# Two chunks per weight piece at the start, a ring of four for x, and half of w2 from f32 in a fused attention and expert kernel

### What is the reference?

```python
mod = (silu(c) @ wmod).reshape(8, 6, 1, -1)          # sa, ca, ga, sb, cb, gb
ga, gb = clamp_away_from_zero(ga), clamp_away_from_zero(gb)   # |.| >= 0.25
h = layernorm(x) * (1 + ca) + sa
# gated linear attention, 4 heads, key 256, value 512 per head
q, k, v = h @ Wq.T, h @ Wk.T, h @ Wv.T
g = log_sigmoid(h @ Wgk1.T @ Wgk2.T + bgk2) / 32      # per-channel log decay
S_t = diag(exp(g_t)) S_{t-1} + k_t v_t^T ; o_t = q_t^T S_t / 32
o = o * rsqrt(mean(o * o, per head) + 1e-5) * rms_w
x = x + ga * ((o * silu(h @ Wg.T)) @ Wout.T)
# mixture of 8 experts, two per token
h = layernorm(x) * (1 + cb) + sb
gate = top2_softmax(h @ router_w.T)
x = x + gb * sum_e gate[:, e] * (gelu(h @ w1[e]) @ w2[e])
```

### What does the change do?

Opening: x of four chunks is loaded ahead; chunks 0 and 1 are projected one after the other from each quarter of a weight (by output columns) as it lands, and their heads and states run in between. Chunk 2 is projected next, the pieces of wmod's middle half come through three buffers instead of five, and the out-projections of chunks 0 and 1 follow the value projection of chunk 3. From pass 3 the old loop is kept. x lies in a ring of four tiles, is loaded once per chunk (chunk 3 twice), and VectorE adds the residual of chunks 0, 1, 14 and 15, GpSimd that of the others. The last sixth of wmod is loaded and multiplied one piece per pass instead of at attention's end. The precast has 72 pieces, sorted by expert with a semaphore for each; of w2 only half is precast, and the other half is gathered from f32. Six tiles instead of four hold gathered rows; the A queue takes 21 of the 39 slots instead of 20.

```diff
-NQA = 20
+NQA = 21
-NPRE = 48
+NRG = 6
+MIDDLE = (1, 6, 2, 5, 3, 4)
...
-    w2b_d = nc.dram_tensor("w2b", [6144, 2048], BF16).ap()
+    w2b_d = nc.dram_tensor("w2b", [3072, 2048], BF16).ap()
+    w2f_d = w2m_d.rearrange("(r c) n -> r (c n)", c=2)
...
-        xln, o_xln = at("xln", 1024, F32)
-        xres, o_xres = at("xres", 1024, F32)
+        xring, o_x = at("xring", 4096, F32)
+        xs = [xring[:, s * 1024:(s + 1) * 1024] for s in range(4)]
...
             def _(sp):
+                def store_y(c):
+                    sp.wait_ge(x1, 2 * c + 2)
+                    sp.dma_start(out=y_d[c * 128:(c + 1) * 128, :], in_=xs[c % 4]).then_inc(d_y[c % 4], 16)
+                def reload_x(c):
+                    sp.wait_ge(d_y[c % 4], 16 * (c // 4))
+                    sp.wait_ge(v_xn2, c - 3)
+                    load_x(c, c % 4)
...
+                for c in range(2, NCH):
+                    store_y(c)
+                    if has(c + 4):
+                        reload_x(c + 4)
...
             def _(g):
+                def pieces(w, w_d, d_w):
+                    for j in range(4):
+                        g.dma_start(out=w[:, j * 4096:(j + 1) * 4096].rearrange("p (c n) -> p c n", c=2),
+                                    in_=w_d[j].rearrange("p (c n) -> p c n", c=2)).then_inc(d_w[j], 16)
...
-                    if k >= 5:
-                        g.wait_ge(t_m2, k - 4)
+                    if k >= 3:
+                        g.wait_ge(t_m2, k - 2)
...
-                precast(0, 5)
-                for i in range(1, 15):
+                precast(0, 3)
+                for i in range(3, 15):
                     O, Rr = i - 1, i - 2
-                    g.wait_ge(d_xr, 16 * (O + 1))
+                    g.wait_ge(d_x[O % 4], 16 * xslot_loads(O))
                     residual(O, 0)
                     residual(O, 1)
-                    precast(5 + (i - 1) * 7, min(5 + i * 7, 2 * NPRE))
+                    if i < 11:
+                        gb_piece(i - 3)
+                    precast(3 + (i - 3) * 6, 9 + (i - 3) * 6)
                     if i == 14:
                         g.wait_ge(t_k, 32)
                         first_w1(0)
                         g.wait_ge(t_v, 64)
-                        first_w2(0)
+                        first_w2(0, (0, 1))
...
-                g.wait_ge(a_Sb, 8 * 15)
-                for k in range(8):
-                    g.dma_start(out=mst3[k],
-                                in_=wmod_d[k * 128:(k + 1) * 128, 5120:6144]).then_inc(d_m3, 16)
-                residual(14, 0)
-                residual(14, 1)
-                residual(15, 0)
                 scatter_rows(13)
-                residual(15, 1)
+                first_w2(0, (2, 3))
                 scatter_rows(14)
                 scatter_rows(15)
...
                 def gather_w2(s, j):
-                    c = 4 * ORDER[s] + j
+                    c = 2 * ORDER[s] + j if j < 2 else 4 * ORDER[s] + j
                     g.indirect_dma_start(
-                        out=w2q[QUEUE[s]][:, j * 4096:(j + 1) * 4096], out_offset=None, in_=w2g_d,
+                        out=w2q[QUEUE[s]][:, j * 4096:(j + 1) * 4096], out_offset=None,
+                        in_=w2g_d if j < 2 else w2f_d,
...
             def _(pe):
+                pe.wait_ge(d_wqk[1], 16)
+                for c in range(2):
+                    pe.wait_ge(a_em, 2 * c + 1)
+                    project(GZ[c][0], wqk, 1, hTs[c]).then_inc(t_q, 1)
...
+                pe.wait_ge(d_wv[1], 16)
+                early_values(1, 0)
+                early_values(1, 1)
+                pe.wait_ge(v_kdT, 1)
+                scores(OB[0])
...
+                for n in range(4):
+                    early_gate(n)
+                early_head(0)
+                early_head(1)
+                for n in range(4, 8):
+                    early_gate(n)
...
-                for i in range(-2, 15):
+                for i in range(3, 15):
...
             def _(ve):
+                def residual(c, hf):
+                    ve.wait_ge(v_m, 2 * c + hf + 1)
+                    xr = xs[c % 4][:, hf * 512:(hf + 1) * 512]
+                    ve.tensor_tensor(out=xr, in0=xr, in1=tmp, op=ALU.add).then_inc(x1, 1)
...
                 add_out(15, 0, R[0])
-                row_gates(13)
-                positions(13)
-                add_out(15, 1, SB)
+                residual(15, 0)
                 evict_h2(14)
                 logits(14, R[2])
+                add_out(15, 1, SB)
+                residual(15, 1)
                 stats2(15)
+                normalize2(15)
                 top2(14)
-                normalize2(15)
```

More of the change, by code:

```diff
@@ L338, in _ @@
                 sp.dma_start(out=rmsc, in_=rms_d).then_inc(d_c, 16)
+                for c in range(1, 4):
+                    load_x(c, c)
                 sp.wait_ge(p_z, 1)
@@ L523, in _, with transposes, mod2_piece @@
             def _(pe):
+                def transposes(dst, src, n, k0=0):
+                    for k in range(n):
+                        mm = pe.transpose(dst[:, k * 128:(k + 1) * 128],
+                                          src[:, (k0 + k) * 128:(k0 + k + 1) * 128], identb)
+                    return mm
+                def mod2_piece(k):
+                    if k == 0:
+                        pe.matmul(OB[1][:, 16:40], identb, zcols[:, 0:24], start=True, stop=False)
+                    pe.wait_ge(d_m2[k % 3], 16 * (k // 3 + 1))
+                    for cc in range(24):
+                        mm = pe.matmul(OB[1][:, 16 + cc:17 + cc], mst2[k % 3][:, cc * 128:(cc + 1) * 128],
+                                       siluc[:, k:k + 1], start=False, stop=(k == 7 and cc == 23))
+                    mm.then_inc(t_m2, 1)
@@ new lines, in cumulate, with chunk_decay, project @@
+                def cumulate(bank, g, hf):
+                    pe.matmul(bank, UT32, g[:, hf * 512:(hf + 1) * 512],
+                              start=True, stop=True).then_inc(t_cum, 1)
+                def chunk_decay(out, g):
+                    for kb in range(8):
+                        mm = pe.matmul(out[:, kb:kb + 1], g[:, kb * 128:(kb + 1) * 128], onec,
+                                       start=True, stop=True)
+                    mm.then_inc(t_ebl, 1)
+                def project(bank, w, j, h):
+                    for k in range(8):
+                        w0 = j * 4096 + k * 512
+                        mm = pe.matmul(bank, h[:, k * 128:(k + 1) * 128], w[:, w0:w0 + 512],
+                                       start=(k == 0), stop=(k == 7))
+                    return mm
@@ new lines, in state_step, with head @@
+                def state_step(k_, vv, h, u0):
+                    for j in range(2):
+                        kb = 2 * h + j
+                        if u0 is not None:
+                            pe.wait_ge(v_U, u0 + j)
+                        mm = pe.matmul(SA if j == 0 else SB, k_[:, kb * 128:(kb + 1) * 128],
+                                       vv[:, h * 512:(h + 1) * 512], start=True, stop=True)
+                    mm.then_inc(t_st, 1)
+                def head(G, h):
+                    n = 4 * G + h
+                    if G == 2:
+                        ob = OB[0]
+                        pe.wait_ge(v_og, 7 if h == 0 else n)
+                    else:
+                        ob = OB[h % 2]
+                        if G == 3 and h == 0:
+                            pe.wait_ge(v_og, 12)
+                        elif G == 3 and h == 1:
+                            pe.wait_ge(v_lg, 2)
+                        else:
+                            pe.wait_ge(v_og, n - 1)
+                    pe.wait_ge(a_Sb, 8 * (G - 1) + 2 * h + 2)
+                    pe.wait_ge(v_am, G + 1)
+                    pe.wait_ge(a_v, n + 1)
+                    attend(ob, am, v, h, True)
+                    if G < NCH - 1:
+                        state_step(kd[G % 2], v, h, 2 * n - 1)
@@ new lines, in _ @@
+                pe.wait_ge(d_gk, 32)
+                pe.wait_ge(v_one, 2)
+                for c in range(2):
+                    pe.wait_ge(v_hT, c + 1)
+                    low_rank(Y2[c], hTs[c])
+                for c in range(2):
+                    pe.wait_ge(v_inner, c + 1)
+                    gate_logits(GZ[c][0], inner2[c], 0)
+                    gate_logits(GZ[c][1], inner2[c], 1)
+                pe.wait_ge(d_wqk[0], 16)
+                for c in range(2):
+                    project(Y2[c], wqk, 0, hTs[c]).then_inc(t_q, 1)
@@ new lines, in _, with early_values @@
+                pe.wait_ge(d_wqk[2], 16)
+                for c in range(2):
+                    pe.wait_ge(a_em, 2 * c + 2)
+                    project(GZ[c][1], wqk, 2, hTs[c]).then_inc(t_k, 1)
+                pe.wait_ge(d_wqk[3], 16)
+                for c in range(2):
+                    pe.wait_ge(v_qe, c + 1)
+                    project(Y2[c], wqk, 3, hTs[c]).then_inc(t_k, 1)
+                def early_values(h, c):
```

(262 more changed lines are left out.)

1303 lines of the change are left out of this document (694 added, 609 removed).

### What did one profiled run look like?

The page is one execution under the profiler, slowest core; times in us unless marked ns, Lnnn a source line. Parts: engine busy times, 40 slices in busy tenths (PEclk is TensorE's granted clock), DMA queues, the critical chain, the costliest instruction groups (busy, mean ns, idle before and its releaser), DMA issues.

```text
span 1544.8 us, 23595 instructions; the slowest of 8 cores (1495.7 to 1544.8 us)
## 1 busy us (share of the span) xinstructions
PE 1267.0 (82%) x7555; PEld 615.9 (40%) x7555; DVE 662.0 (43%) x1724; ACT 437.1 (28%) x861; POOL 558.6 (36%) x614
## 2 busy tenths in 40 slices
PE   1327696997999889898883388999898998999994
PEld 0113342443444444444441244444444444444442
DVE  0103364665666766665556322333323332333241
ACT  1114253554455455455440011111111111111110
POOL 5000111222121112222132256566666666666651
PEclk9967798998999999999996699999999999999998
DMA  9999998988999989998689399625952882355355
GB/s 175 171 181 164 154 116 131 149 133 128 125 151 136 131 137 141 144 134 137 97 147 174 86 165 204 190 42 124 338 119 40 261 271 42 44 155 144 49 143 151
DMA packets 75606, 221.02 MB, mean 143 GB/s; under 512 B 41662, under 2 KB 42046, under 8 KB 64736
## 3 DMA queue, kind: packets, MB, share of 16 engines
q0 software_dynamic: 67712, 192.86, 70.4%
q1 hardware_dynamic: 7776, 26.65, 6.4%
HBM read 531.13 MB, written 88.67 MB: 401 GB/s over the span
## 4 chain that ended last, share of the span: by engine, by line
PE 50%; DMA 31%; issue 6%; DVE 5%; POOL 3%; another core or an unknown queue 3%; ACT 0%; DVEq 0%; POOLq 0%; SPq 0%; ACTq 0%
PE R L840 16%; DMA xres<-x 13%; PE R L600 9%; PE SA L866 7%; PE SB L866 7%; DMA y<-xres 7%; DMA rg<-xrows,gidx 4%; PE R L607 3%; PE T L575 2%; DMA wo<-wmod 2%; PE O L575 2%; DMA y<-yb,sidx 2%; DMA xrows<-rowl,posi 1%; POOL xres L414 1%
## 5 line engine op out<-in xcount | busy, mean ns | idle before, releaser
L1040 ACT ACTIVATE he<-R 128x512 bf16<-128x512 f32 x156 | 90.5, 597 | 579.1 <-PE R L840 331.5
L1105 DVE TENSOR_SCALAR hT<-T,modc 128x128 bf16<-128x128 bf16 x440 | 115.8, 335 | 115.7 <-PE T L575 78.2
L422 POOL DMA_INDIRECT xrows<-row,posi x28 | 28.5, 1016 | 372.9 <-DVE posi L1207 358.5
L840 PE MATMUL R<-wqk,hT 128*128 128x512 bf16 x640 | 156.4, 387 | 8.4 <-issue 4.7
L840 PE MATMUL R<-wg,hT 128*128 128x512 bf16 x608 | 148.6, 383 | 8.7 <-issue 7.8
L600 PE MATMUL R<-wqk,hT 128*128 128x512 bf16 x512 | 125.1, 401 | 16.5 <-DMA wqk<-WqkT 16.5
L600 PE MATMUL R<-wg,hT 128*128 128x512 bf16 x512 | 120.0, 384 | 17.8 <-DMA wg<-WgT 17.8
L600 PE MATMUL R<-wv,hT 128*128 128x512 bf16 x512 | 120.8, 385 | 16.7 <-DMA wv<-WvT 16.5
L607 PE MATMUL R<-wo,ogT 128*128 128x512 bf16 x496 | 121.3, 394 | 14.5 <-DMA wo<-WoutT 7.7
L866 PE MATMUL SA<-wv,heT 128*128 128x512 bf16 x320 | 122.2, 382 | 8.2 <-issue 8.2
L1462 DVE SCALAR_TENSOR_TENSOR yb<-SA,gate,gbc 128x512 f32<-128x512 f32 x39 | 29.3, 751 | 229.6 <-PE SB L866 113.3
(11 more groups left out here) (225 smaller groups left out, 1913.4 us busy)
## 6 DMA issues: line engine op xcount, KB each, us to landing
w1b<-w1t POOLq DMA_DIRECT2D x48, 512.0 KB
w2b<-w2t POOLq DMA_DIRECT2D x48, 512.0 KB
xln<-x SPq DMA_DIRECT2D x17, 512.0 KB, 18.4
xres<-x SPq DMA_DIRECT2D x15, 512.0 KB
y<-xres SPq DMA_DIRECT2D x15, 512.0 KB
wo<-wmod POOLq DMA_DIRECT2D x8, 768.0 KB, 86.6
wo<-wmod POOLq DMA_DIRECT2D x8, 512.0 KB, 23.1
wqk<-WqkT POOLq DMA_DIRECT2D x8, 512.0 KB, 46.0
```

What stands on the lines that cost most here:

```text
L422: g.indirect_dma_start(out=rows_d, out_offset=bass.IndirectOffsetOnAxis(posi[:, k:k + 1], 0), in_=(row[c % 2] if c < 14 else rowl[c - 14]) ...
L840: mm = pe.matmul(R[(4 * s + j) % 3], hT2[s % 2][:, k * 128:(k + 1) * 128], w1q[q][:, w0:w0 + 512], start=(k == 0), stop=(k == 7))
L1040: act.activation(out=he[s % 2][:, j * 512:(j + 1) * 512], in_=R[(4 * s + j) % 3], func=AF.Gelu).then_inc(a_he, 1)
L1105: mm = ve.tensor_scalar(out=dst[:, k * 128:(k + 1) * 128], in0=src[:, k * 128:(k + 1) * 128], scalar1=col(c_scale, k), scalar2=col(c_bias, ...
```

### How long did it take before?

| what | value |
|---|---|
| three runs | 1532.8, 1637.7 and 1659.7 us |
| profiled execution, its own time and span | 1546.3 us, 1544.8 us |
| span of the cores, shortest to longest | 1495.7 to 1544.8 us |
| TensorE busy | 1267.0 us (82%) |
| VectorE, ScalarE, GpSimd busy | 662.0, 437.1, 558.6 us |
| DMA moved | 221.0 MB, mean 143 GB/s |
| chain that ended last, by engine | PE 50%, DMA 31%, issue 6%, DVE 5%, POOL 3% |

### What happened to the run time?

The edit saved 3.8% of the run time.

The changed kernel took 0.9615 of the time of the kernel before, 95% interval 0.9554 to 0.9677: 3.85% faster. Over ten runs each, the changed kernel's quickest was 1474.25 us and the old one's 1532.79, the medians were 1500.73 and 1572.6 us; the medians hold runs with a lower clock on one die, which the ratio leaves out. The profiled execution took 1483.25 us.

A forecast was written before the change was run, and what follows sets the result against it. The prediction took three stages to lie on the path one behind the other: opening, passes and the stretch to the experts, with the experts at zero. 1533 - 40 - 27 - 20 = 1446 us; predicted 1445 us, range 1400 to 1540.

The forecast's parts named there:

- The opening: Up to the out-projection of chunk 2: projections and state work move into TensorE's idle time, nearly one pass drops out, 40 us.
- the smaller precast: In the passes: a quarter fewer precast pieces, together with the ring, remove the 23.1 us wait for tmp.
- The eleven passes: From chunk 2's out-projection pass on: each pass falls from 42.5 to 40 us, 27 us in all.
- TensorE's work at 36.8 us per pass: In the passes: TensorE busy 86.5% of the stretch, 36.8 us of each 42.5 us pass.
- the ring of four for x: In the passes: with fewer precast pieces, removes the 23.1 us wait for tmp, GpSimd's residual waiting for x.
- From the last pass to the experts: From the last pass to the first expert product, 124.3 us before: 20 us less.
- the wait for the last sixth of wmod: Between last pass and experts: this 16.5 us wait goes, within the 20 us forecast.
- part of the delay of the scatters: Between last pass and experts: shorter transfers ahead of the scatters, counted with the wmod wait in the 20 us.
- The experts: The experts' stage, nearly all TensorE: no change, zero taken.
- earlier row gathers: In the experts' stage: earlier row gathers help; no size of their own, the stage taken as zero.
- the slower gathers of w2's f32 half: In the experts' stage: half of w2 at 170 instead of 337 GB/s, 6 us more per change of expert, mostly hidden.
- The sum: Whole kernel: the stage gains of 40, 27 and 20 us taken from 1533 give 1446 us.

### Why was the prediction wrong in the passes and right elsewhere, in part by luck?

**Main cause.** The kernel is 3.85% faster because attention ends at 811.1 instead of 875.1 us on the slowest core: 48.4 us were gained before the pass with the out-projection of chunk 2 (pass 3), where two chunks are now worked on while the weights arrive, and 22.6 between the last pass and the experts; the passes between gave 7.0 us back. The smaller precast is the condition for keeping the gain: with all of w2 precast again, eight pieces per pass, the rest of the change took 1.0037 of the time before, its passes 45.3 us each, though its opening was as short. The smaller precast alone, in the old kernel, gave a ratio of 0.9853.

**The opening (40 us forecast, 48.4 measured): right in direction and nearly in size, its cause shown in part.** The forecast fed two chunks from each weight piece that lands, so that nearly one whole pass drops out. TensorE did 38.5 us of work between 50 and 100 us instead of 17.0, while the DMA engines were full in both. Waiting for whole weights instead of pieces took 16.9 us of the gain away, 8.9 by the time the experts begin. That the rest is the second chunk is read from the traces and wasn't tried alone, and one rival is open: the old kernel issued 19 precast pieces before pass 3, the new one issues three. In the old kernel TensorE waited once in its opening for GpSimd's residual, which waited for x (us in total, times, longest):

```profile
PE R L671 <- DVE tmp L1121: 13.4, 1, 13.4
```

In the old kernel with the smaller precast alone, 14 pieces before pass 3, this wait was gone and pass 3 began 10.5 us earlier, at 273.0 instead of 283.5 us. So some 10 us could be had here from less traffic alone, which the forecast did not count in this stage; how much of the 48.4 us it is was not separated.

**The eleven passes (27 us less forecast, 7.0 more measured): wrong.** The step that failed took all eleven passes, from the third on, to be alike, at 40 us. Ten of them were, at 40.3, but pass 3 took 71.3. In the old order the scatter of chunk i - 2 was issued in pass i and its row tile was needed again in pass i + 1; in the new order chunk 0 is routed only in pass 3, its scatter is issued behind a piece of wmod and six precast pieces, and VectorE needs the tile in the same pass. It waited 23.3 us. With this one scatter issued ahead of the pieces the kernel took 0.9426 of the time before, and the passes 448.9 us, 18 less than before; pass 3 then still took 52.1 us. The new order had to be followed for the first pass, not only for the steady one: for each tile that is used again, what frees it and what stands ahead of that in its queue.

The room in the passes was read too wide as well. The forecast put TensorE's work at 36.8 us per pass, from a window of 260 to 860 us that reaches beyond the passes. The window of the old passes alone (length, busy us of TensorE, its weight loads, VectorE, ScalarE and GpSimd, granted clock, DMA share, GB/s) gives 430.1 us, 39.1 per pass, so that 40 left next to nothing for delay:

```profile
283.50:750.80 467.30, 430.09 (x2576) 207.23 (x2576) 302.54 (x737) 237.17 (x485) 88.11 (x121) 0.97 0.92 136
```

**Why the other ten passes got shorter: right in size, half wrong in cause.** The forecast gave it to the ring of four for x and to the smaller precast together. The old kernel with the smaller precast alone, five pieces per pass and its x still in one tile, had passes of 39.4 us and no wait for x. The wait had named the tile, but what made the tile late was the traffic, and at five pieces the ring was not needed. The changed kernel has six pieces per pass where the old one had seven, as its opening issues so few; with six, and x loaded a second time behind the store as in the old kernel, its passes took 41.6 us instead of 40.3. How much of this is the chain and how much the second load is not shown. The Trainium skill, "DMA: Bandwidth & Descriptors", section "Issuing engines are not separate DMA queues", says that transfers issued by different engines run on the same 16 DMA engines and interleave; this case agrees: GpSimd's wait for SyncE's loads of x, 38.4 us in the old passes, fell away when GpSimd issued fewer pieces of its own.

**From the last pass to the experts (20 us forecast, 22.6 measured): right.** The forecast took away the wait for the last sixth of wmod and part of the delay of the scatters. The first, 16.5 us, is gone. It needs a queue without a backlog too: with the full precast the stretch took 124.2 us although that wait was gone there as well, and TensorE waited 30.3 us for gathered rows instead of 15.5. The smaller precast alone does not give it either: in the old kernel it left the stretch at 122.0 us, 24.6 of them the wait for wmod.

**The experts (nothing forecast, +0.9 us measured): right as a sum, partly by luck, and wrong as a mechanism.** The forecast took earlier row gathers to help and the slower gathers of w2's f32 half to be mostly hidden. On the slowest core they were not: they cost 16.0 us in the old kernel (669.7 to 685.7 us) and 19.2 us in the new one (651.4 to 670.6). In the new one 13.7 of these are idle time of TensorE for which the trace shows no cause (32.7 us instead of 19.0), so how the f32 half costs it stays open. The rest of the change, six tiles for gathered rows and an earlier order of gathers among it, gave back 18.3 us (669.7 to 651.4); these were not separated. The cores differ: on cores 0 to 3 the f32 half cost 3 to 5 us in the new kernel, and their experts' stage as a whole became 11 to 14 us shorter.

**The sum.** 87 us were forecast and 63.1 measured on the slowest core. The stall explains most of the difference: with the first scatter ahead of the pieces that core's span was 1456.7 us, 88.1 below the kernel before. That this meets the 87 is partly luck, as its stages gave 47.5, 18.4, 20.1 and 2.1 us where 40, 27, 20 and nothing were forecast. Against the quickest run before, 1532.8 us, the forecast of 1445 us was 5.7% less, and the ratio measured 3.85% less.

### What carries over to other kernels?

When a stage is made shorter, add up the background work that runs in its queue: here eight cast pieces per pass, with the other traffic, went with passes of 45.3 us, where undisturbed passes took 39.6 with six. Work that is moved out of one stage, as the precast was out of the opening, has to fit into the next. Small transfers that free a tile go ahead of bulk pieces in the same queue, and the first pass of a new order is checked for this by itself. A wait names the tile that came late; before the tile is doubled, take away traffic and see whether it still is late.

### What did the runs show of the hardware?

A scatter of 128 rows that was issued behind a cast piece of 256 KB and six of 512 KB (as written) landed 33.6 us after its second half was issued. The Trainium skill, "DMA: Bandwidth & Descriptors", section "Two DMAs through the same engine are not ordered", says that the descriptors of one queue of a DMA engine start in order; the trace agrees, as the wait of 23.3 us vanished when the scatter was issued first.

Waits cost more here than their length, because TensorE's granted clock was lower behind them. In a pass with the full precast it worked at full clock ahead of a wait of 6.6 us for VectorE, which ended at 472.6 us, and at 0.50 of it behind the wait, the lower of its two levels (1.2 instead of 2.4 GHz); eight matmuls took 3.57 us there and 1.89 ahead of it (length, busy us of TensorE, its weight loads, VectorE, ScalarE and GpSimd, granted clock, DMA share, GB/s):

```profile
459.20:461.00 1.80, 1.80 (x10) 0.83 (x9) 1.50 (x3) 0.69 (x3) 0.00 (x0) 1.00 1.14 261
472.70:476.20 3.50, 3.50 (x10) 1.27 (x11) 2.37 (x9) 0.00 (x0) 0.00 (x0) 0.50 0.85 87
```

In ten passes with the full precast TensorE was busy for 399.3 us at a mean clock of 0.95; in the ten with the scatter first it did the same work (2397 and 2393 matmuls) in 382.9 us at 1.00:

```profile
288.00:684.90 396.90, 382.90 (x2393) 186.25 (x2393) 273.46 (x664) 212.92 (x439) 78.73 (x107) 1.00 0.88 125
```

Of the 55.7 us between the lengths of those two stretches (452.6 and 396.9), VectorE's waits for scatters make up 35.9 and TensorE's longer busy time 16.4.
